# A decoder layer on eight cores: the tail cut in halves, row means taken out of the output matrix, two tables on ScalarE, and one reciprocal as a power on GpSimd

## The chip, the cores and the metric

The kernel runs on the 8 cores of one Trainium2 chip. Every core runs the same program on 512 tokens (256 that come before its own, and its own 256), in fp32, and no core waits for another. The metric is the device time of the slowest core in microseconds (us), lower is better. Names: PE is TensorE, DVE is VectorE, ACT is ScalarE, POOL is GpSimd, SP is SyncE, whose queue issues all transfers.

## The reference, cut to what matters

```python
def _layernorm(x, axis=-1, eps=1e-05):
    m = jnp.mean(x, axis=axis, keepdims=True)
    v = jnp.var(x, axis=axis, keepdims=True)
    return (x - m) / jnp.sqrt(v + eps)
...
    def _L0_attn_ref(x, Wr, Wk, Wv, Wg, Wo, time_decay, time_first, tm_k, tm_v, tm_r, tm_g, ln_w, ln_b):
...
        xx = jnp.concatenate([x[:, 1:2, :], x[:, :-1, :]], axis=1) - x
...
        r = xr @ Wr.T
        k = xk @ Wk.T
        v = xv @ Wv.T
        g = jax.nn.sigmoid(xg @ Wg.T)
...
                kv = k_t[..., :, None] * v_t[..., None, :]
                o = jnp.einsum('bhi,bhij->bhj', r_t, S + u[None, :, :, None] * kv)
                S = w[None, :, :, None] * S + kv
...
        y = o * g @ Wo.T
        mu = jnp.mean(y, axis=-1, keepdims=True)
        var = jnp.mean((y - mu) ** 2, axis=-1, keepdims=True)
        return (y - mu) * jax.lax.rsqrt(var + EPS) * ln_w + ln_b

    def _L0_xattn_ref(B, T, C, w, u, k, v):
...
                y = (A * p + E * vt) / (A * q + E)
...
    def _L0_ffn_ref(x, base_w, base_b, router_w, router_b, lora_A, lora_B):
...
        result = jnp.einsum('bsd,od->bso', x, base_w) + base_b
        logits = jnp.einsum('bsd,ed->bse', x, router_w) + router_b
...
        top_vals, top_idx = jax.lax.top_k(probs, 2)
...
        mid = jnp.einsum('nd,edr->ner', xf, lora_A)
        mid = mid * gate[:, :, None]
        lora_out = jnp.einsum('ner,erd->nd', mid, lora_B)
        return result + SCALING * lora_out.reshape(b, s, d_out)
    x = x + _L0_attn_ref(_layernorm(x, axis=-1), ...)
    x = x + _L0_xattn_ref(4, 512, 512, L0_xattn_w, L0_xattn_u, _layernorm(x, axis=-1), ctx_2048)
    x = x + _L0_ffn_ref(_layernorm(x, axis=-1), ...)
```

## The kernel before

A core works on four tiles of 128 tokens: tiles 0 and 1 are the half before its own (only their states are kept), tiles 2 and 3 are its own and give the output. There are no loops on the chip. Each engine runs a list of steps written out in the source, in order, and semaphores order the engines among themselves.

Four stages follow one another. From the start to about 42 us come the loads, the first norm and the four projections of tiles 0 and 1 (`project`). From 42 to 132 us come the four projections of tiles 2 and 3, the attention of all four tiles (`head_sums`, `chunk_states`, `read_states` on PE, the products and sums around them on POOL, DVE and ACT) and the output projections (`output_projection`, four, into the PSUM banks `bk`). Then comes the tail, for tiles 2 and 3: the norm of `y` (statistics by `row_stats`, `moments`, `add_eps` on DVE, the inverse root by `inverse_root` on POOL, `centre` and `attention_residual` on DVE), the second norm, the keys in channel layout in `bk` (`add_table`, `add_kn`), and the scan over tokens. For the scan ACT takes the exponentials (`later_exp`, `own_logs`, `own_exp`, after the `clamp` on DVE), POOL multiplies by the context (`later_terms`, `own_term`), DVE runs the scans of q and p (`scan_sums`), then `denominator`, `reciprocal` and `quotient`; POOL adds the `numerator`. The quotient `yv` is added to the residual twice: by PE in token layout for the norm and the output (`add_x1`, `add_wkv`), and by DVE in channel layout (`transpose_x1`, `x2_to_channels`) as the weights of `lora_down` and `ffn_base`. `router` on DVE is a chain of small steps on 8 columns; `ffn_lora` closes a tile on PE, `result` adds on DVE, and SP stores.

`inverse_root` (L375) is the one place where a power is taken: a tensor_tensor on POOL with the operation pow and exponent -0.5, on one column. `centre_lora` (L477, POOL) takes the column means out of the lora matrix before `lora_down`; its means come from `sum_lora` on PE and `fetch_mean_a` on ACT. `keep_warm` (L880) stands for matmuls whose output nobody reads, placed in the waits of the tail; there are 31 of them. The position tables `ktab` are made on POOL (`position_tables`, 3 steps near 13 to 20 us; `position_table`, one step per own tile).

Of the kernel before, what the change touches and what calls it, by code (L numbers as in the profile page):

```python
# [21 lines left out]
P = 128  # L22
# [31 lines left out]
ROUTE = 11  # L54
# [4 lines left out]
for _n, _w in (("ident", P), ("heads", P), ("iota_n", L + 1), ("iota_r", L), ("chunk", Q), ("expert", NE),  # L59
               ("carry", 1), ("before", T), ("left", T), ("steps", T)):  # L60
    CST[_n] = (_at, _at + _w)
    _at += _w
# [4 lines left out]
def constants(half):  # L67
# [12 lines left out]
    put("left", (T - 1 - np.arange(T))[None])  # L80
# [12 lines left out]
def decoder_layer(nc, x, ctxT, wrT, wkT, wvT, wgT, woT, baseT, loraA, loraB, params, lnw, lnb, baseb, routb, cst,  # L93
                  out):
    with ExitStack() as ctx:
# [22 lines left out]
        def late(n, shape):  # L118
# [9 lines left out]
        rb_sb = sb("rb_sb", [P, NE])  # L128
        nlam = sb("nlam", [P, KT])
# [3 lines left out]
        wneg, nwp, ew, cbias = (sb(n, [P, KT]) for n in ("wneg", "nwp", "ew", "cbias"))  # L133
# [28 lines left out]
        mhalf = sb("mhalf", [P, 1])  # L162
# [4 lines left out]
        growth = vctx  # L167
# [35 lines left out]
        warm_ready, zeroed, tab_pool, tab_dve, tab_act, scan_tab, xdecay_tab = (sem(n) for n in (  # L203
            "warm_ready", "zeroed", "tab_pool", "tab_dve", "tab_act", "scan_tab", "xdecay_tab"))
# [22 lines left out]
        y_full, cen_ready, x1_ready, kn_ready, knT_full, kp_ready, ol_ready, dc_ready = (sem(n) for n in (  # L227
            "y_full", "cen_ready", "x1_ready", "kn_ready", "knT_full", "kp_ready", "ol_ready", "dc_ready"))
# [4 lines left out]
        x1T_full, x2_full, x2_ready, bias_ready, x2T_ready, fixed = (sem(n) for n in (  # L233
            "x1T_full", "x2_full", "x2_ready", "bias_ready", "x2T_ready", "fixed"))
# [17 lines left out]
        place = lambda k, n: main(n) if k == 3 else n  # L252
        tile = lambda ap, w: ap.rearrange("p (n s) -> p n s", s=w)
# [12 lines left out]
        def _(sp):  # L266
# [3 lines left out]
            def load_ctx(s):  # L270

                after(sp, ev_ready, TT * s)
                sp.wait_ge(tab_pool, 3)
                sp.dma_start(vctx[:], ctxT[s]).then_inc(ctx_ld[s], 16)
# [56 lines left out]
            load_weight("r")  # L331
            load_x(3)
            load_positions()
            load_weight("k")
            load_x(2)
            load_lnb()
            load_lnw()
            load_weight("v")
            load_wo()
            load_weight("g")  # L340
            load_up()
            load_ctx(PREFIX)
            load_ffn_bias()
            load_ctx(MAIN)
            load_lora()
            load_base()
# [8 lines left out]
        def _(pool):  # L355
            tt, ts = pool.tensor_tensor, pool.tensor_scalar

            def zeros():

                pool.memset(mhalf[:], -0.5).then_inc(zeroed, 1)  # L360
                pool.memset(bdk[:], 0.0).then_inc(zeroed, 1)
                pool.memset(bdr[:], 0.0).then_inc(zeroed, 1)
# [8 lines left out]
            def inverse_root(k, n):  # L371

                pool.wait_ge(zeroed, 3)
# [3 lines left out]
            def by_rate(dst, tokens, rate):  # L377

                shape = [P, dst.shape[1], KT, P]
                tokens = tokens.rearrange("p (t w) -> p t w", w=P).unsqueeze(2).broadcast_to(shape)  # L380
                tt(dst, tokens, rate[:, :].unsqueeze(1).unsqueeze(3).broadcast_to(shape), ALU.mult).then_inc(tab_pool, 1)

            def position_tables():

                pool.wait_ge(pos_ld, 16)
                pool.wait_ge(tab_dve, 4)
                by_rate(ktab[:], con["left"], wneg)
                by_rate(growth[:], con["before"], nwp)
                pool.wait_ge(tab_pool, 2)
                tt(ktab[:], ktab[:], growth[:], ALU.add).then_inc(tab_pool, 1)  # L390

            def position_table(n):

                m = main(n)

                pool.wait_ge(kp_ready, m + 1)
                by_rate(ktab[:, m:m + 1], con["steps"][:, m * P:(m + 1) * P], nwp)
# [66 lines left out]
            def numerator(n):  # L464
                pool.wait_ge(cv_ready, main(n) + 1)
                pool.wait_ge(p_ready, main(n) + 1)
                tt(ownv[:, n % 2], pq[n % 2][:, 1, :, 0:P], ownv[:, n % 2], ALU.add).then_inc(num_ready, 1)
# [20 lines left out]
            position_tables()  # L488
            decayed_queries(0)
            decayed_queries(1)  # L490
            decayed_keys(0)
            product(0, 0)
            product(0, 1)
            product(0, 2)
            add_ln_bias(0)
            inverse_root(0, 2)
            inverse_root(0, 3)
            product(0, 3)
            add(0, 1)
            decayed_keys(1)  # L500
            add_ln_bias(1)
            product(0, 4)
            add_ln_bias(2)
            shift_difference(2)
            shift_difference(3)
            product(1, 0)
            product(1, 1)
            add(0, 2)
            product(1, 2)
            add(0, 3)  # L510
            product(1, 3)
            add(0, 4)
            product(1, 4)
            add(1, 1)
            add_ln_bias(3)
            add(1, 2)
            decayed_keys(2)
            product(2, 0)
            decayed_queries(2)
            add(1, 3)  # L520
            product(2, 1)
            inverse_root(1, 0)
            ones_matrix()
            product(2, 2)
            decayed_keys(3)
            product(2, 3)
            product(2, 4)
            inverse_root(2, 0)
            add(1, 4)
            add(2, 1)  # L530
            add(2, 2)
            product(3, 0)
            product(3, 1)
            decayed_queries(3)
            later_terms(0)
            inverse_root(1, 1)
            product(3, 2)
            inverse_root(2, 1)
            add(2, 3)
            product(3, 3)  # L540
            add(2, 4)
            add(3, 1)
            product(3, 4)
            later_terms(1)
            add(3, 2)
            position_table(2)
# [5 lines left out]
            position_table(3)  # L552
# [3 lines left out]
            numerator(2)  # L556
            later_terms(3)
            own_term(3)
            numerator(3)
            centre_lora()  # L560
            add_ffn_bias(2)
            inverse_root(3, 2)
            inverse_root(3, 3)
            correct(2)
# [5 lines left out]
        def _(act):  # L570
            fn = act.activation

            def decay_exp():
                act.wait_ge(p_ld, 16)
                fn(nlam[:], pp["td"], ACT.Exp).then_inc(tab_act, 1)

            def tables():
                act.wait_ge(c_ld, 16)
                act.wait_ge(tab_dve, 5)
# [4 lines left out]
                fn(ew[:], wneg[:], ACT.Exp).then_inc(tab_act, 1)  # L584

# [76 lines left out]
            def keys(n):  # L662
                act.wait_ge(zeroed, 3)
# [51 lines left out]
            def own_logs(n):  # L715

                act.wait_ge(tab_dve, 4)
# [9 lines left out]
            def fetch_x2(n):  # L727
# [3 lines left out]
                act.copy(x_sb[:, n, :], bk[n % 2][:]).then_inc(x2_ready, 1)  # L731

# [22 lines left out]

            def router_exp(n):
# [900 lines left out]
```

## Time and profile before

| | |
|---|---|
| median of 3 runs | 172.61 us (172.33 to 172.86) |
| profiled execution, device time | 172.19 us |
| span of the slowest core in it | 170.3 us (cores 168.8 to 170.3) |
| busy PE, DVE, POOL, ACT | 158.4, 138.5, 111.4, 96.2 us |
| chain that ended last, by engine | PE 47%, DVE 28%, issue 11%, POOL 6% |

The device time is 1.89 us above the span, which runs from the first to the last instruction of the core. Busy shares are means over stages with different limits, so the stages are to be read apart. A busy time of PE has modelled ends; two instructions that overlap in the pipeline are both counted from their start.

### The profile page before, as it was taken

How to read it: one execution, taken by the hardware profiler on the slowest of the kernel's cores; microseconds unless marked ns; L12 is line 12 of the kernel's file. 1: busy time of each engine (PE TensorE's matmuls, PEld its weight loads, DVE VectorE, ACT ScalarE, POOL GpSimd, SP SyncE). 2: the span in 40 equal slices, each digit the busy share in tenths (PEclk: the TensorE clock that was granted, in tenths of full speed). 3: DMA queues.
4: the chain of work that ended last, by engine and by line, in shares of the span. 5: the costliest groups of instructions: out<-in, count | busy, mean ns of one | idle time of the engine just before them, and what ended most of it. 6: DMA issues, size and time to landing. Idle time of an engine off the chain costs nothing.

```text
span 170.3 us, 2629 instructions; the slowest of 8 cores (168.8 to 170.3 us)
## 1 busy us (share of the span) xinstructions
PE 158.4 (93%) x808; PEld 123.2 (72%) x808; DVE 138.5 (81%) x236; ACT 96.2 (56%) x245; POOL 111.4 (65%) x114
## 2 busy tenths in 40 slices
PE   7399999999999999999999999899999799999792
PEld 7298888777999788758976867689763557885550
DVE  1569948592699948979889996999998899999672
ACT  0511389999839987257979997874200346300240
POOL 8208628799819862959988499396871478591252
PEclk9969999999999999999999999999999999999999
DMA  5799982000000000000017000000064000000003
GB/s 151 230 316 332 309 304 94 0 4 0 0 4 2 0 0 4 0 0 0 2 34 213 4 0 2 0 0 4 15 222 198 0 4 0 0 0 0 2 4 123
DMA packets 3614, 10.97 MB, mean 64 GB/s; under 512 B 656, under 2 KB 1296, under 8 KB 2832
## 3 DMA queue, kind: packets, MB, share of 16 engines
q1 hardware_dynamic: 3600, 10.80, 19.8%
q8 instruction: 6, 0.10, 0.2%
q14 instruction: 8, 0.07, 0.1%
HBM read 10.28 MB, written 0.52 MB: 63 GB/s over the span
## 4 chain that ended last, share of the span: by engine, by line
PE 47%; DVE 28%; issue 11%; POOL 6%; DMA 3%; ACT 2%; DVEq 1%; POOLq 1%; SPq 0%; ACTq 0%
PE pj L899 24%; PE st L924 5%; PE hs L911 5%; PE bk L949 4%; DVE xnT L1383 4%; PE st L938 4%; DVE states L1300 4%; DMA x_sb<-x 3%; DVE mix_sb L1245 2%; DVE st_bn L1204 2%; DVE turned L1306 2%; POOL prod L441 2%; DVE w_v L1373 2%; DVE norm L1224 2%; PE hs L874 2%
## 5 line engine op out<-in xcount | busy, mean ns | idle before, releaser
L441 POOL TENSOR_TENSOR prod<-rT,kd 128x512 f32<-128x512 f32 (+6 forms) x28 | 26.0, 943 | 13.7 <-ACT kd L651 6.6
L1245 DVE SCALAR_TENSOR_TENSOR mix_sb<-xx,par,xnT 128x256 f32<-128x256 f32 x32 | 27.1, 906 | 2.9 <-PE pj L899 2.9
L651 ACT ACTIVATE kd<-kT,wpow 128x16 f32<-128x16 f32 (+5 forms) x96 | 24.1, 336 | 1.3 <-POOL prod L441 1.2
L1300 DVE TENSOR_TENSOR_SCAN states<-wscan,states 128x544 f32<-128x544 f32 x16 | 22.5, 1436 | 2.7 <-ACT states L688 2.6
L450 POOL TENSOR_TENSOR oT<-oT,muls 128x448 f32<-128x448 f32 (+6 forms) x28 | 22.3, 796 | 1.9 <-DVE muls L1291 0.5
L375 POOL TENSOR_TENSOR rstd<-var,mhalf 128x1 f32<-128x1 f32 x14 | 8.6, 615 | 18.3 <-DVE var L1213 11.5
L938 PEld LDWEIGHTS st<-states,bdr 128*128 128x128 f32 x128 | 17.3, 191 | 3.7 <-issue 3.3
L938 PE MATMUL st<-states,bdr 128*128 128x128 f32 x128 | 18.2, 290 | 0.8 <-issue 0.4
L911 PE MATMUL hs<-prod,cc 128*128 128x512 f32 (+1 forms) x40 | 17.7, 550 | 0.0
L924 PEld LDWEIGHTS st<-vexp,bdk 128*128 128x128 f32 x128 | 15.5, 192 | 1.8 <-issue 1.6
L924 PE MATMUL st<-vexp,bdk 128*128 128x128 f32 x128 | 16.0, 275 | 0.0
L688 ACT COPY states<-st 128x512 f32<-128x512 f32 x16 | 9.2, 587 | 10.8 <-PE st L924 10.7
L899 PE MATMUL pj<-mix_sb,w_g 128*128 128x256 f32 x64 | 14.8, 379 | 0.0
L899 PE MATMUL pj<-mix_sb,w_k 128*128 128x256 f32 x64 | 14.5, 380 | 0.0
L899 PE MATMUL pj<-mix_sb,w_v 128*128 128x256 f32 x64 | 14.5, 379 | 0.0
L949 PE MATMUL bk<-w_o,oT 128*128 128x512 f32 x32 | 14.4, 595 | 0.0
L899 PE MATMUL pj<-mix_sb,w_r 128*128 128x256 f32 x64 | 14.3, 379 | 0.0
L899 PEld LDWEIGHTS pj<-mix_sb,w_g 128*128 128x128 f32 x64 | 11.9, 190 | 2.8 <-issue 1.4
L899 PEld LDWEIGHTS pj<-mix_sb,w_k 128*128 128x128 f32 x64 | 11.9, 190 | 2.1 <-issue 0.5
L899 PEld LDWEIGHTS pj<-mix_sb,w_v 128*128 128x128 f32 x64 | 12.0, 190 | 2.0 <-issue 0.5
L899 PEld LDWEIGHTS pj<-mix_sb,w_r 128*128 128x128 f32 x64 | 11.9, 190 | 1.5
L1306 DVE STREAM_TRANSPOSE turned<-st 128x512 f32<-128x512 f32 x16 | 11.1, 700 | 2.1 <-PE st L938 2.0
(141 smaller groups left out, 301.4 us busy)
## 6 DMA issues: line engine op xcount, KB each, us to landing
x_sb<-x SPq DMA_DIRECT2D x4, 256.0 KB, 6.3
w_r<-wrT SPq DMA_DIRECT2D x1, 1024.0 KB, 8.0
w_k<-wkT SPq DMA_DIRECT2D x1, 1024.0 KB, 11.5
w_v<-wvT SPq DMA_DIRECT2D x1, 1024.0 KB, 16.1
w_o<-woT SPq DMA_DIRECT2D x1, 1024.0 KB, 18.6
w_g<-wgT SPq DMA_DIRECT2D x1, 1024.0 KB, 20.4
vctx<-ctxT SPq DMA_DIRECT2D x2, 512.0 KB, 4.9
w_r<-baseT SPq DMA_DIRECT2D x1, 1024.0 KB, 7.5
```

The costliest lines, as they stand in the source:

```text
L441: ins = tt(tile(prod[:, k % RING, a:z], L - d), chunks(rT[:, at(n)])[:, :, d:L], src, ALU.mult)
L450: tt(o[:, :, d:L], o[:, :, d:L], tile(muls[:, mul_ring(n, j) % RING, a:z], L - d), ALU.add).then_inc(added, 1)
L651: ins = fn(tile(kd[:, k % 2, a + c * w:a + c * w + w], L - d), tile(kT[:, at(n), c, :], L)[:, :, 0:L - d], ACT.Copy, scale=by)
L688: act.copy(states[n % 2][:, c, :, 1:NX], st[c % BANKS][:, :].rearrange("p (n j) -> p j n", j=D)).then_inc(sd_ready, 1)
L899: ins = pe.matmul(pj[u][:, c * T:(c + 1) * T], cols(w_sb[n][:, k, :], U * u + c), src[:, k, :], start=(k == 0), stop=(k == KT - 1))
L911: pe.matmul(hs[k % 2][:, 0:w], heads, prod[:, k % RING, 0:w], start=True, stop=True).then_inc(sum_done, 1)
L924: ins = pe.matmul(st[c % BANKS][:, g * P:(g + 1) * P], bdk[:, c * GT + g, :], vexp[:, c * GT + g], start=True, stop=True)
L938: ins = pe.matmul(st4[c % BANKS][:, g], bdr[:, c * GT + g, :], states[n % 2][:, c, :, Q * g:Q * g + Q], start=True, stop=True)
L949: ins = pe.matmul(bk[n % 2][:], oT[:, n % 2, k, :], w_sb["o"][:, k, :], start=(k == 0), stop=(k == KT - 1))
L1245: stt(mixes[n][:, c, :], xx[:, c, :], pp["tm_" + n][:, c:c + 1], xnT[:, c, 1:T + 1], ALU.mult, ALU.add).then_inc(mix_ready[n], 1)
L1300: dve.tensor_tensor_scan(rows, wscan[:, c, :], rows, 0.0, ALU.mult, ALU.add).then_inc(s_ready, 1)
L1306: dve.transpose(by_turn[:, c], st4[c % BANKS].rearrange("p g j q -> p q g j")).then_inc(turn_ready, 1)
```

## The change

The order of all five lists is new. The steps themselves change as follows.

- Output matrix centred: DVE sums the rows of `w_o` (`row_sums_wo`), ACT subtracts their means from it (`centre_wo`, four steps). The projection then has mean zero over channels, so the norm of `y` needs only its mean square: ACT squares `y` with a running sum (`squares`), DVE scales that (`mean_square`), and `scale_y` takes the place of `centre`. `row_stats`, `moments` and `add_eps` of that norm go.
- Tables on ScalarE: ACT makes `ktab` (`prefix_positions`, `prefix_table`, `main_table`); POOL's five table steps go.
- Tail in halves: for tile 3 the scans, the denominator, the reciprocal, the quotient and what PE does with them are cut into two halves of 256 columns (`parts`, `channels`).
- `x2_to_channels` on DVE goes. For tile 2 PE adds the quotient onto the transposed residual (`add_wkv_transposed`) and ACT copies the sum out (`fetch_x2T`). For tile 3 ACT copies the transposed residual (`fetch_x1T`), PE multiplies it ahead of the quotient (`first_share`) and adds the quotient's part by halves (`lora_share`, `base_share`).
- The reciprocal of tile 2 moves from DVE to POOL, as a power of minus one over 512 columns.
- All `keep_warm` of the tail go. Two small steps of `router` become one.

```diff
-            def reciprocal(n):
-                dve.wait_ge(den_ready, main(n) + 1)
-                dve.reciprocal(flat(den[:, n % 2]), flat(den[:, n % 2])).then_inc(rec_ready, 1)
...
+            def reciprocal(n, p):
+                d = flat(den[:, n % 2, channels(n, p)])
+                pool.wait_ge(den_ready, part(n, p) + 1)
+                tt(d, d, mone[:, :].broadcast_to([P, d.shape[1]]), ALU.pow).then_inc(rec_ready, 1)
...
+            def centre_wo(k):
+                act.wait_ge(wo_means, 1)
+                fn(w_sb["o"][:, k], w_sb["o"][:, k], ACT.Identity, bias=wo_mean[:, k:k + 1]).then_inc(wo_ready, 1)
+            def squares(n):
...
+                fn(norm[:, n % 2, :], bk[n % 2][:], ACT.Square, accum_out=sq[:, n:n + 1]).then_inc(sq_ready, 1)
...
+            def fetch_x1T(n):
+                act.wait_ge(x1T_full, main(n) + 1)
+                act.copy(x2T[:, n % 2], by_channel(hs[n % 2][:, :])).then_inc(x1T_ready, 1)
...
+            def first_share(n):
...
+                pe.wait_ge(centred, 1)
...
+                for k in range(KT):
+                    pe.matmul(st[n % 2][:, 0:P + NE], x2T[:, n % 2, k, :], a_sb[:, k, :], start=(k == 0), stop=False)
+                for k in range(KT):
+                    pe.matmul(pj[n % 2][:], x2T[:, n % 2, k, :], w_sb["base"][:, k, :], start=(k == 0), stop=False)
...
             own_term(2)
-            numerator(2)
+            numerator(2, 0)
+            reciprocal(2, 0)
+            centre_lora()
             later_terms(3)
...
-            keep_warm(12)
-            keep_warm(1)
```

The tail on POOL, before, from the context product of tile 2 (L457) over the inverse root, own term (L462) and numerator (L467) of tile 2 to the same of tile 3 and the lora matrix (L477):

```order
L457 TENSOR_TENSOR ekv<-ekv,vctx 128x4x128
L375 TENSOR_TENSOR rstd<-var,mhalf 128x1
L462 TENSOR_TENSOR w_g<-mix_sb,vctx 128x512
L467 TENSOR_TENSOR w_g<-w_k,w_g 128x512
L457 TENSOR_TENSOR ekv<-ekv,vctx 128x4x128
L462 TENSOR_TENSOR w_g<-mix_sb,vctx 128x512
L467 TENSOR_TENSOR w_g<-w_v,w_g 128x512
L477 TENSOR_TENSOR a_sb<-a_sb,kT 128x544
```

The same place now (L455 is the power, on the denominators, which lie in `xnT`):

```order
L439 TENSOR_TENSOR ekv<-ekv,vctx 128x4x128
L379 TENSOR_TENSOR rstd<-var,mhalf 128x1
L444 TENSOR_TENSOR w_g<-mix_sb,vctx 128x512
L450 TENSOR_TENSOR w_g<-w_k,w_g 128x512
L455 TENSOR_TENSOR xnT<-xnT,mone 128x512
L465 TENSOR_TENSOR a_sb<-a_sb,kT 128x544
L439 TENSOR_TENSOR ekv<-ekv,vctx 128x4x128
L444 TENSOR_TENSOR w_g<-mix_sb,vctx 128x512
```

The power and the lora matrix now stand ahead of tile 3's context product and own term.

The tail on DVE, before, from the denominator of tile 2 (L1379) over its reciprocal (L1383) and quotient (L1388) to tile 3's scan of p:

```order
L1379 TENSOR_TENSOR xnT<-w_k,mix_sb 128x512
L1383 RECIPROCAL xnT<-xnT 128x512
L1388 TENSOR_TENSOR w_g<-w_g,xnT 128x512
L1363 COPY ekv<-w_k 128x8
L1344 TENSOR_SCALAR mix_sb<-mix_sb 128x512
L1373 SCALAR_TENSOR_TENSOR w_v<-xdecay,ekv 128x516
```

And now, from the same denominator (L1468) to the first half of tile 3's reciprocal (L1473):

```order
L1468 TENSOR_TENSOR xnT<-w_k,mix_sb 128x512
L1431 TENSOR_SCALAR mix_sb<-mix_sb 128x512
L1479 TENSOR_TENSOR w_g<-w_g,xnT 128x512
L1461 SCALAR_TENSOR_TENSOR w_v<-xdecay,ekv 128x258 x2
L1284 BN_STATS st_bn<-bk 128x6
L1288 BN_AGGR mv<-st_bn 128x2
L1293 TENSOR_SCALAR var<-mv 128x1
L1468 TENSOR_TENSOR xnT<-w_v,mix_sb 128x256
L1473 RECIPROCAL xnT<-xnT 128x256
```

The quotient of tile 2 (L1479) now waits for POOL, and all of tile 3's scans stand behind it.

The tail on PE, before, from the last keys (L967) to the first product with the base matrix (L1028); L880 are the `keep_warm`:

```order
L967 MATMUL bk<-cc,norm 128x128 x4
L880 MATMUL st<-cc 128x128 x7
L975 MATMUL bk<-x_sb,cc 128x512
L880 MATMUL st<-cc 128x128
L981 MATMUL bk<-cc,w_g 128x128 x4
L865 MATMUL hs<-cc,x_sb 128x128 x4
L996 MATMUL pj<-a_sb,kT 128x136 x4
L880 MATMUL st<-cc 128x128 x13
L1017 MATMUL st<-a_sb,xx 128x136 x4
L1028 MATMUL pj<-w_r,xx 128x512 x4
```

And now, from the last keys (L1011) over `add_wkv` of tile 2 (L1026) and `first_share` of tile 3 (L1082, L1084) to `lora_down` of tile 2 (L1068):

```order
L1011 MATMUL bk<-cc,norm 128x128 x4
L1035 MATMUL hs<-cc,x_sb 128x128 x4
L1019 MATMUL bk<-x_sb,cc 128x512
L1035 MATMUL hs<-cc,x_sb 128x128 x4
L1019 MATMUL bk<-x_sb,cc 128x512
L1026 MATMUL bk<-cc,w_g 128x128 x4
L1082 MATMUL st<-a_sb,xx 128x136 x4
L1084 MATMUL pj<-w_r,xx 128x512 x4
L1040 MATMUL hs<-w_g,cc 128x512
L1068 MATMUL st<-a_sb,xx 128x136 x4
```

Nothing stands on PE any more between the last keys and the quotient but the four steps on the residual, and behind the quotient's `add_wkv` all the work of the third norm and the feed-forward part remains.

## Rows read from the trace of the kernel before

**Rows 1.** Spans and granted TensorE clock of two cores.

```profile
core 0: 170.3 us, clock 0.990
core 1: 169.3 us, clock 1.000
```

**Rows 2.** Busy time by stretch: us, PE, PEld, DVE, ACT, POOL, PEclk, DMA, GB/s.

```profile
6.20:8.50 2.30, 1.35 (x8) 1.16 (x9) 1.36 (x3) 0.94 (x3) 0.56 (x1) 0.79 0.93 255
8.50:10.00 1.50, 1.50 (x9) 1.50 (x8) 0.26 (x2) 0.84 (x3) 0.00 (x0) 0.50 0.97 307
10.00:11.70 1.70, 1.70 (x12) 1.70 (x12) 1.64 (x5) 0.00 (x0) 0.00 (x0) 0.72 0.97 272
...
42.00:132.20 90.20, 87.56 (x467) 68.23 (x465) 80.52 (x121) 59.77 (x151) 62.66 (x68) 1.00 0.09 33
132.20:146.00 13.80, 12.26 (x60) 7.89 (x59) 12.90 (x21) 6.12 (x15) 9.55 (x8) 1.00 0.00 1
146.00:170.30 24.30, 19.55 (x107) 13.29 (x105) 18.22 (x46) 5.11 (x13) 11.31 (x9) 1.00 0.07 23
```

**Rows 3.** Timeline, a small product and the tail: start us, us, engine, line, operation.

```profile
101.57 0.34 POOL L441 TENSOR_TENSOR prod<-rT,kd 128x64 f32<-128x64 f32 x1
...
132.56 0.69 DVE L1204 BATCH_NORM_STATS2 st_bn<-bk 128x6 f32<-128x512 f32 x1
...
136.43 1.23 DVE L1373 TENSOR_TENSOR_SCAN w_k<-xdecay,ekv 128x516 f32<-128x516 f32 x1 [0.53 <-ACT ekv L713]
136.44 2.19 POOL L457 TENSOR_TENSOR ekv<-ekv,vctx 128x512 f32<-128x512 f32 x1 [1.08 <-ACT ekv L713]
...
139.34 1.46 POOL L375 TENSOR_TENSOR rstd<-var,mhalf 128x1 f32<-128x1 f32 x1 [0.70 <-DVE var L1213]
...
140.77 1.46 POOL L462 TENSOR_TENSOR w_g<-mix_sb,vctx 128x512 f32<-128x512 f32 x1
...
141.13 3.35 DVE L1383 RECIPROCAL xnT<-xnT 128x512 f32<-128x512 f32 x1
...
142.31 1.19 POOL L467 TENSOR_TENSOR w_g<-w_k,w_g 128x512 f32<-128x512 f32 x1
...
144.52 1.17 DVE L1388 TENSOR_TENSOR w_g<-w_g,xnT 128x512 f32<-128x512 f32 x1
```

**Rows 4.** Groups of POOL by shape: count, busy us, mean ns of one, idle before.

```profile
L375 POOL TENSOR_TENSOR rstd<-var,mhalf 128x1 f32<-128x1 f32 x14 | 8.6, 616 | 17.6 <-DVE var L1213 10.7 <-ACT norm L754 6.8
...
L467 POOL TENSOR_TENSOR w_g<-w_k,w_g 128x512 f32<-128x512 f32 x1 | 1.2, 1188 | 0.1
```

**Rows 5.** The power's line alone: shortest, median and longest in ns, first and last start.

```profile
L375 POOL TENSOR_TENSOR rstd<-var,mhalf x14: 549/550/1455, 4.9 to 160.8; 128x1 f32<-128x1 f32 x14
```

**Rows 6.** Timeline of PE, ACT and POOL around the feed-forward part, columns as in rows 3.

```profile
146.12 0.63 ACT L725 ACTIVATE mix_sb<-mix_sb 128x512 f32<-128x512 f32 x1 [1.27 <-DVE mix_sb L1344]
146.15 1.06 PE L981 MATMUL bk<-cc,w_g 128*128 128x128 f32 x8
...
148.67 0.28 ACT L737 ACTIVATE kT<-pj 128x136 f32<-128x136 f32 x1 [1.44 <-PE pj L996]
148.85 0.58 ACT L731 COPY x_sb<-bk 128x512 f32<-128x512 f32 x1
149.52 2.27 POOL L477 TENSOR_TENSOR a_sb<-a_sb,kT 128x544 f32<-128x544 f32 x1
...
151.88 1.17 PE L1017 MATMUL st<-a_sb,xx 128*128 128x136 f32 x8 [0.41 <-issue]
...
152.89 3.60 PE L1028 MATMUL pj<-w_r,xx 128*128 128x512 f32 x8
```

**Rows 7.** Timeline of the end of the span, columns as in rows 3.

```profile
165.96 1.10 PE L1037 MATMUL pj<-w_v 128*128 128x512 f32 x2
167.18 0.88 DVE L1439 SCALAR_TENSOR_TENSOR x_sb<-pj,rstd,x_sb 128x256 f32<-128x256 f32 x2 [1.53 <-POOL x_sb L473]
```

**Rows 8.** Groups of DVE: count, busy us, mean ns of one, idle before.

```profile
L1350 DVE TENSOR_REDUCE sums<-ekv 128x8 f32<-128x1024 f32 x2 | 2.4, 1190 | 0.0
```

More of the change, by code:

```diff
@@ L53 @@
 RING = 3
-ROUTE = 11
+ROUTE = 10
 CST = {}
@@ L59 @@
 for _n, _w in (("ident", P), ("heads", P), ("iota_n", L + 1), ("iota_r", L), ("chunk", Q), ("expert", NE),
-               ("carry", 1), ("before", T), ("left", T), ("steps", T)):
+               ("carry", 1), ("before", T), ("steps", T)):
     CST[_n] = (_at, _at + _w)
@@ L252, in decoder_layer @@
         place = lambda k, n: main(n) if k == 3 else n
+        last = TILES - 1
+        parts = lambda n: 2 if n == last else 1
+        part = lambda n, p: main(n) + p
+        channels = lambda n, p: slice(KT // 2 * p, KT // 2 * (p + 1)) if n == last else slice(0, KT)
         tile = lambda ap, w: ap.rearrange("p (n s) -> p n s", s=w)
@@ L371, in inverse_root @@
             def inverse_root(k, n):
-                pool.wait_ge(zeroed, 3)
+                pool.wait_ge(zeroed, 4)
                 pool.wait_ge(var_ready[k], place(k, n) + 1)
                 tt(rstd[k][:, n:n + 1], var[k][:, n:n + 1], mhalf[:], ALU.pow).then_inc(rstd_ready[k], 1)
[L377 to L397, printed above, removed]
             def shift_difference(n):
@@ L514, in _ @@
+            add_ln_bias(2)
             add(1, 1)
-            add_ln_bias(3)
[L516 to L524, printed above, removed]
+            add(1, 2)
+            add(1, 3)
+            product(2, 0)
+            add(1, 4)
+            decayed_queries(2)
+            product(2, 1)
+            decayed_keys(2)
@@ L584, in tables, with prefix_positions, prefix_table, main_table @@
                 fn(ew[:], wneg[:], ACT.Exp).then_inc(tab_act, 1)
+            def prefix_positions():
+                act.wait_ge(pos_ld, 16)
+                act.wait_ge(tab_dve, 8)
+                for c in range(KT):
+                    fn(ktab[:, :, c, :], by_tiles(con["before"]), ACT.Identity, scale=turns[:, c:c + 1],
+                       bias=offset[:, c:c + 1]).then_inc(positions_ready, 1)
+            def prefix_table():
+                for c in range(KT):
+                    act.wait_ge(positions_ready, c + 1)
+                    fn(ktab[:, :, c, :], ktab[:, :, c, :], ACT.Copy, scale=rate[:, c:c + 1]).then_inc(ktab_ready, 1)
+            def main_table(n):
+                act.wait_ge(kp_ready, n - TT + 1)
+                for c in range(KT):
+                    ins = fn(ktab[:, n % TT, c, :], con["steps"][:, n % TT * P:(n % TT + 1) * P], ACT.Copy,
+                             scale=nwp[:, c:c + 1])
+                ins.then_inc(main_tab, 1)
             def scan_tables():
@@ L975, in add_x1, with add_wkv @@
                 pe.matmul(bk[n % 2][:], ident, x_sb[:, n, :], start=True, stop=False)
-            def add_wkv(n):
-                pe.wait_ge(yT_ready, main(n) + 1)
-                for c in range(KT):
+            def add_wkv(n, p):
+                pe.wait_ge(yT_ready, part(n, p) + 1)
+                of = channels(n, p)
+                for c in range(of.start, of.stop):
                     ins = pe.matmul(cols(bk[n % 2], c), yv[:, n % 2, c, :], ident, start=False, stop=(c == KT - 1))
-                ins.then_inc(x2_full, 1)
+                if p + 1 == parts(n):
+                    ins.then_inc(x2_full, 1)
             def transpose_x1(n):
@@ L987, in transpose_x1, with add_wkv_transposed @@
                 pe.wait_ge(mul_done, SLOTS * TILES)
-                transposes(hs[n % 2], [cols(x_sb[:, n, :], c) for c in range(KT)]).then_inc(x1T_full, 1)
+                for k in range(KT):
+                    ins = pe.matmul(cols(hs[n % 2], k), cols(x_sb[:, n, :], k), ident, start=(k == 0), stop=(n == last and k == KT - 1))
+                ins.then_inc(x1T_full, 1)
+            def add_wkv_transposed(n):
+                pe.wait_ge(yT_ready, part(n, 0) + 1)
+                pe.matmul(hs[n % 2][:], ident, flat(yv[:, n % 2]), start=False, stop=True).then_inc(x2T_full, 1)
             def sum_lora():
@@ L1566, in _ @@
             gate(3)
-            row_stats(1, 2)
-            moments(1, 2)
-            add_eps(1, 2)
-            centre(2)
+            prefix_sums(0)
+            mean_square(2)
+            scale_y(2)
             attention_residual(2)
```

531 lines of the change are left out of this document (287 added, 244 removed).

## The prediction

> **What bounds the kernel now.** I read the cores first: they agree within 1%, and core 0, the slowest, has a span of 170.3 us [rows 1]; its device time was 172.19 us, so 1.89 us lie around the span. Then the busy time by stretch [rows 2]. From 42.0 to 132.2 us PE is busy for 87.56 of 90.20 us, at full clock: the middle is bound by PE, and an order of steps that keeps the same PE work can win at most 2.65 us there. From 132.2 us on it is different: PE's work there includes 31 idle matmuls of `keep_warm`, and DVE is busy for 12.90 of 13.80 us up to 146 us. Last the tail in order of time [rows 3]: DVE's reciprocal of tile 2 takes 3.35 us (141.13 to 144.48), and its quotient starts at 144.52. From there 25.8 us are left to the end of the span. The reader is to see in these rows that POOL, too, is on the way: the numerator of tile 2 ends at 143.50, behind an inverse root that waited 0.70 us and took 1.46 us beside DVE.
>
> **The change part by part.** I make the sum on the span of the profiled execution.
>
> *Start and middle.* POOL loses five table steps and DVE three small statistics for each of four tiles; ACT gains 8 + 8 + 4 + 4 steps (tables, `centre_wo`, `squares`). ACT is busy for only 59.77 of 90.20 us in the middle [rows 2], so most of its new work fits. But PE is the bound, and its work stays. The gain lies between 2.65 us (no idle time of PE left) and a loss of about 2 us where an evacuation that PE waits for now stands behind a new ACT step. I take a gain of 0.5 us. The two sums of 1.19 us each [rows 8] that move from the middle to the tail on DVE take the place of the `row_stats` (0.69 us [rows 3]), moments and added eps that go there: even.
>
> *Tail, up to the numerator.* DVE now makes the statistics of tile 3's second norm ahead of the scan of q, not behind it. So POOL's inverse root finds its operand when the context product ends: 0.55 us in place of 0.70 + 1.46 us, 1.6 us gained. The numerator of tile 2 ends at 143.50 - 1.6 = 141.9.
>
> *The power.* Then POOL takes the power over 128x512; call its time X. The trace has a power only on one column: 0.55 us [rows 5]. A step of two operands takes 1.19 us on 512 columns [rows 4] and 0.34 us on 64 [rows 3]; a straight line through the two gives 0.22 us for one column (estimate). So the first column of the power costs 0.33 us more than that of a product. From below: this excess is paid once, X = 1.19 + 0.33 = 1.5 us. From above: it is paid for every column, X = 512 x 0.33 = 169 us. The two rows are equally near, one in its operation and one in its size, and I know no reason to believe either end: a power is a long chain of dependent steps, so one column shows mostly its delay, and a loop hides part of it. I take the geometric middle, **X = 16 us**, and keep both ends for the range.
>
> The Trainium skill, GPSIMD Engine Reference, section 7, says that a dependent fp32 step costs 4 cycles, and section 3.1 that longer loop bodies run about 3 operations per cycle. As an estimate by that page: 0.33 us are 396 cycles at its 1.2 GHz, some 99 steps, which at 3 per cycle are 33 cycles a column, 14 us for 512; the forecast below would be 183.4 us. No row here shows the loop itself.
>
> *Behind the power.* Everything of tile 2 and 3 waits for it. On DVE `quotient` of tile 2 waits, with all of tile 3's scans, denominators and reciprocals queued behind; on POOL `centre_lora` and tile 3's context product and own term; on PE `add_wkv` of tile 2, and behind it `first_share` and the rest. Only the four steps on the residual stand ahead. What is left on PE behind it, by the rows: 30 passes of 512 columns at 3.60/8 = 0.45 us, 13.5 us; three groups of 136 columns at 1.17 us, 3.5 us [rows 6]; two `add_wkv` at 1.06 us, 2.1 us; ACT's copy of `fetch_x2T` between them, 0.6 us by L731 [rows 6]; two small transposes, 0.6 us. Together 20.3 us. Ahead of it the quotient, 0.9 us (1.17 in [rows 3] beside POOL, which is free of two-operand work here for part of it). Behind it 3.2 us from the end of the last `ffn_lora` (167.06) to the end of the span [rows 7]. DVE's path to the first half of tile 3's quotient (two half scans, statistics, two half reciprocals at 3.35/2, 9.2 us in all) arrives just when PE wants it, after 9.3 us: hidden, but with no room. `centre_lora` (1.3 us alone, 2.27 beside a scan [rows 6]) ends about when `add_wkv` does.
>
> *The clock.* With X at 16 us PE has nothing to do for over 10 us, and no `keep_warm` fills it. Early in this trace, after idle stretches of about a microsecond each, the granted clock goes to 0.79, 0.50 (that is 1.2 GHz) and 0.72 before it is 1.00 again [rows 2]; that is 0.21 x 2.30 + 0.50 x 1.50 + 0.28 x 1.70 = 1.7 us of PE's work. I add 1.7 us once; it can be more.
>
> Sum: 141.9 - 0.5 + X + 0.9 + 20.3 + 3.2 + 1.7 = 167.5 + X. With X = 16 us a span of 183.5 us, and 1.9 us around it: **185.4 us** device time. Against the profiled execution's 172.19 us this is 8% slower; against the median of 172.61 us about the same.
>
> **The rivals.** *The power costs what a product costs (faster).* With X = 1.5 us the quotient is early, and PE waits for `centre_lora` in its stead. In the trace its mean waits for `sum_lora` on PE until 148.67 us; now `sum_lora` runs long before, and the mean waits for ACT's list: tile 3's exponent ends at 146.75 [rows 6], 1.6 us earlier now, with one copy (0.58) more ahead of it, then 0.28 us: 146.0. Then 1.3 us for `centre_lora`, 19.2 us of PE (20.3 without the first `add_wkv`), 3.2 us, less 0.5: 169.2 us, device time 171.1 us, 0.6% faster than the profiled execution; 172.8 us if the clock falls in the waits that are left. For it speaks that all other two-operand steps on POOL cost alike per column. Against it speaks the 0.55 us for a single column. It decides from the other side: faster where X is below 4.5 us (2.8 us with a fall of the clock), as 167.5 + X then passes 170.3. [...]
>
> *The delay of a column is hidden little or not at all.* Two columns in flight make X 85 us and the time 254 us; none overlapped 169 us and 338 us. For it speaks the size of the excess, 0.33 us; against it that a loop over 512 columns offers much to overlap.
>
> *The middle turns against the change.* If ACT's new steps make PE wait by 2 us and X is small, the result is 173.6 us, about 1% slower, with the same trace of the tail. POOL's and DVE's smaller load there speaks against it.
>
> **How the numbers follow.** A measurement here can tell a change of about 0.3% from none. Forecast (X from 6.6 to 46 us, 176 to 215 us): 0.60. Columns hardly overlapped (X above 46 us): 0.28. Power as cheap as a product: 0.09, of which 0.06 faster, 0.02 the same and 0.01 slower. The middle: 0.03, of which 0.01 the same. So faster 0.06, same 0.03, slower 0.91. The range must leave out no more than 0.2: below 176 us lie 0.12 (the cheap power and the middle); of the 0.28, about 0.08 lie above 290 us (X above 121 us). The range is 176 to 290 us.
>
> **What would show it.** The row of the power on 128x512, on POOL after the numerator of tile 2: X itself, and the quotient of tile 2 that starts right behind it. DVE and PE idle up to there, with POOL named as what ended the wait. PE's granted clock well below 1.00 in the stretch behind the wait. From the power's end to the span's end about 26 us. The numerator of tile 2 ending at 141.4 us, 2.1 us earlier than in the trace; PE's idle time between 42 us and the last output projection hardly changed. The prediction is wrong if the power takes under 4.5 us, or if its loop overlaps nothing.

## The result, and the profile after

The kernel after the change takes 253.16 us (median of 4 runs, 252.56 to 253.77), the kernel before 172.74 us (172.33 to 173.50) beside it: a ratio of 1.465, 95% interval 1.459 to 1.471. It is slower by 80.4 us. The forecast was 185.4 us: the sign was right, and the time lies inside the range, but the size was off by 68 us. Ratios, here and below, leave out executions in a second, slower state, in which the cores of one die show a lower clock and the kernel before takes up to 193 us.

The slowest and the fastest core of the profiled execution, span and granted clock (a bracket names the rows of the kernel before that the lines answer) [answers rows 1]:

```profile
core 3: 250.8 us, clock 0.836
...
core 7: 247.9 us, clock 0.835
```

All eight are late alike, so it is the program and not one core. Next the page's picture of the span in 40 slices, for PE and its clock, and the chain that ended last by engine:

```profile
PE   6799999999999999999999800000000000009884
...
PEclk9999999999999999999999985555555555556999
...
POOL 44%; PE 29%; issue 11%; ACT 6%; DVE 6%; DMA 1%; DVEq 0%; POOLq 0%; ACTq 0%
```

Before, POOL held 6% of the chain; now it holds 44%, and PE has a hole of 13 slices, in which its clock goes to half. The power's line alone has 33% of the chain. Two groups of the page name the hole (count, busy us, mean ns of one, idle before and what ended it) [answers rows 4 and 5]:

```profile
L455 POOL TENSOR_TENSOR xnT<-xnT,mone 128x512 f32<-128x512 f32 x1 | 81.9, 81947 | 0.0
...
L1479 DVE TENSOR_TENSOR w_g<-w_g,xnT 128x256 f32<-128x256 f32 (+1 forms) x3 | 2.5, 865 | 80.7 <-POOL xnT L455 80.7
```

One instruction, the power on 128x512, takes 81.95 us. DVE's quotient waits 80.7 us for it. The timeline of core 3 shows what lies on both sides (start us, us, engine, line, operation, idle before) [answers rows 3, 6 and 7]:

```profile
134.95 2.19 POOL L439 TENSOR_TENSOR ekv<-ekv,vctx 128x512 f32<-128x512 f32 x1 [1.72 <-ACT ekv L723]
...
137.11 0.72 POOL L379 TENSOR_TENSOR rstd<-var,mhalf 128x1 f32<-128x1 f32 x1
...
139.79 1.59 POOL L450 TENSOR_TENSOR w_g<-w_k,w_g 128x512 f32<-128x512 f32 x1
...
141.34 81.95 POOL L455 TENSOR_TENSOR xnT<-xnT,mone 128x512 f32<-128x512 f32 x1
...
223.26 1.33 POOL L465 TENSOR_TENSOR a_sb<-a_sb,kT 128x544 f32<-128x544 f32 x1
223.32 1.82 DVE L1479 TENSOR_TENSOR w_g<-w_g,xnT 128x512 f32<-128x512 f32 x1 [80.66 <-POOL xnT L455]
...
225.19 2.07 PE L1026 MATMUL bk<-cc,w_g 128*128 128x128 f32 x8 [81.34 <-DVE w_g L1479]
...
227.05 2.02 PE L1082 MATMUL st<-a_sb,xx 128*128 128x136 f32 x8
...
246.53 1.02 PE L1116 MATMUL pj<-w_v 128*128 128x512 f32 x2
247.66 0.88 DVE L1525 SCALAR_TENSOR_TENSOR x_sb<-pj,rstd,x_sb 128x256 f32<-128x256 f32 x2 [1.81 <-PE pj L1116]
```

The span is 141.34 + 81.95 + 27.5 us: the stretch ahead of the power, the power, and 27.5 us from its end (223.29) to the end of the span. The busy time by stretch on the same core says how fast PE is on the way (us, PE, PEld, DVE, ACT, POOL, PEclk, DMA, GB/s) [answers rows 2]:

```profile
42.00:131.00 89.00, 87.69 (x468) 68.51 (x467) 71.72 (x115) 70.84 (x178) 62.45 (x67) 1.00 0.10 28
...
146.00:222.00 76.00, 0.00 (x0) 0.00 (x0) 0.00 (x0) 0.00 (x0) 76.00 (x1) 0.51 0.00 0
222.00:226.00 4.00, 0.81 (x4) 0.81 (x5) 2.68 (x2) 0.00 (x0) 4.00 (x3) 0.50 0.00 0
226.00:230.00 4.00, 4.00 (x16) 3.48 (x16) 3.90 (x7) 0.00 (x0) 2.31 (x3) 0.50 0.00 0
230.00:235.00 5.00, 4.12 (x10) 1.56 (x10) 5.00 (x7) 0.59 (x1) 1.66 (x3) 0.98 0.00 0
```

From 42 us to the end of the output projections (131.0 us here, 132.2 before) PE is busy for all but 1.31 us, where 2.64 us were idle before. Behind the power it works at 1.2 GHz, half of full speed, up to about 230 us.

### The profile page after: what moved, and what is told of

It is laid out like the page before. It is cut to its first block, busy times and chain, and to the rows that moved or that the text cites. A ratio compares the mean times of both kernels' runs of the same rounds, so it can differ in the third digit from the quotient of the medians.

```text
span 250.8 us, 2588 instructions; the slowest of 8 cores (247.9 to 250.8 us)
## 1 busy us (share of the span) xinstructions
PE 158.6 (63%) x772; PEld 120.1 (48%) x772; DVE 125.3 (50%) x234; ACT 107.2 (43%) x275; POOL 184.0 (73%) x112
## 4 chain that ended last, share of the span: by engine, by line
POOL 44%; PE 29%; issue 11%; ACT 6%; DVE 6%; DMA 1%; DVEq 0%; POOLq 0%; ACTq 0%
POOL xnT L455 33%; PE pj L943 10%; PE st L982 5%; POOL prod L423 3%; PE st L968 3%; PE hs L955 3%; POOL oT L432 2%; ACT bdr L669 2%; PE pj L1084 2%; PE pj L1107 1%; PE bk L993 1%; ACT kd L661 1%; DMA x_sb<-x 1%; POOL kw L396 1%; POOL ekv L439 1%
## 5 line engine op out<-in xcount | busy, mean ns | idle before, releaser
L455 POOL TENSOR_TENSOR xnT<-xnT,mone 128x512 f32<-128x512 f32 x1 | 81.9, 81947 | 0.0
L1026 PE MATMUL bk<-cc,w_g 128*128 128x128 f32 x16 | 3.1, 358 | 81.3 <-DVE w_g L1479 81.3
L1479 DVE TENSOR_TENSOR w_g<-w_g,xnT 128x256 f32<-128x256 f32 (+1 forms) x3 | 2.5, 865 | 80.7 <-POOL xnT L455 80.7
L1026 PEld LDWEIGHTS bk<-cc,w_g 128*128 128x128 f32 x16 | 2.8, 259 | 82.2 <-DVE w_g L1479 82.2
L750 ACT COPY xx<-hs 128x512 f32<-128x512 f32 x1 | 0.6, 587 | 89.7 <-PE hs L1040 89.7
L423 POOL TENSOR_TENSOR prod<-rT,kd 128x512 f32<-128x512 f32 (+6 forms) x28 | 24.7, 894 | 16.5 <-issue 7.1
L1383 DVE TENSOR_TENSOR_SCAN states<-wscan,states 128x544 f32<-128x544 f32 x16 | 21.9, 1385 | 4.3 <-ACT states L698 4.2
L1328 DVE SCALAR_TENSOR_TENSOR mix_sb<-xx,par,xnT 128x256 f32<-128x256 f32 x32 | 18.5, 639 | 1.7 <-PE pj L943 1.6
L955 PE MATMUL hs<-prod,cc 128*128 128x512 f32 (+1 forms) x40 | 18.4, 554 | 0.8 <-DVE muls L1374 0.5
L392 POOL TENSOR_TENSOR x_sb<-x_sb,lnb_sb 128x512 f32<-128x512 f32 x4 | 5.0, 1272 | 16.7 <-DMA lnb_sb<-lnb 16.7
## 6 DMA issues: line engine op xcount, KB each, us to landing
w_g<-wgT SPq DMA_DIRECT2D x1, 1024.0 KB, 20.3
```

The lines of the kernel that those rows point to most:

```text
L423: ins = tt(tile(prod[:, k % RING, a:z], L - d), chunks(rT[:, at(n)])[:, :, d:L], src, ALU.mult)
L455: tt(d, d, mone[:, :].broadcast_to([P, d.shape[1]]), ALU.pow).then_inc(rec_ready, 1)
L955: pe.matmul(hs[k % 2][:, 0:w], heads, prod[:, k % RING, 0:w], start=True, stop=True).then_inc(sum_done, 1)
L1328: stt(mixes[n][:, c, :], xx[:, c, :], pp["tm_" + n][:, c:c + 1], xnT[:, c, 1:T + 1], ALU.mult, ALU.add).then_inc(mix_ready[n], 1)
L1383: dve.tensor_tensor_scan(rows, wscan[:, c, :], rows, 0.0, ALU.mult, ALU.add).then_inc(s_ready, 1)
```

## The experiments

Three theories of the power stood against each other: a price per column, a start price with cheap columns, and a price that hangs on the exponent. Two further questions were what the rest of the change is worth, and what the fall of the clock costs.

### The reciprocal of tile 2 back on DVE

Everything else of the change stays.

```diff
             numerator(2, 0)
-            reciprocal(2, 0)
...
             denominator(2, 0)
+            reciprocal(2, 0)
             clamp(3)
```

> The changed kernel with one part undone: the reciprocal of tile 2 is taken by DVE again, right after its denominator; everything else as in the change. Theory (the power alone made the loss, 81.95 us of it): the quotient no longer waits for POOL, DVE gives 3.35 us to the reciprocal, and PE then waits for centre_lora; device time 171 us, between 169.5 and 173. Rival (the new order or the new steps cost something of their own that the long wait only covers): over 174 us.

Measured: 170.80 us (170.49 to 171.30) against 172.55 us, ratio 0.990, interval 0.986 to 0.993. The same kernel once more, on another chip:

> The kernel after with tile 2's reciprocal on DVE once more, now beside the next kernel on one chip. If its gain of 1.0% is the kernel's: a ratio of 0.987 to 0.993 again. If it was the chip's: 0.997 to 1.003.

Measured: ratio 0.990 again (0.986 to 0.993). So the power alone makes the change slower, by 82 us, and all other edits together are worth 1.0%. The timeline of the first run's slowest core, 7, around the reciprocal:

```profile
140.72 3.35 DVE L1472 RECIPROCAL xnT<-xnT 128x512 f32<-128x512 f32 x1
...
144.26 0.68 DVE L1478 TENSOR_TENSOR w_g<-w_g,xnT 128x512 f32<-128x512 f32 x1
...
144.86 2.37 DVE L1460 TENSOR_TENSOR_SCAN w_v<-xdecay,ekv 128x258 f32<-128x258 f32 x2
144.92 0.27 ACT L755 ACTIVATE kT<-pj 128x136 f32<-128x136 f32 x1
145.00 1.16 PE L1025 MATMUL bk<-cc,w_g 128*128 128x128 f32 x8 [0.82 <-DVE w_g L1478]
145.26 1.42 POOL L465 TENSOR_TENSOR a_sb<-a_sb,kT 128x544 f32<-128x544 f32 x1 [3.54 <-ACT kT L755]
...
146.78 1.16 PE L1081 MATMUL st<-a_sb,xx 128*128 128x136 f32 x8 [0.62 <-issue]
...
153.38 0.69 DVE L1478 TENSOR_TENSOR w_g<-w_g,xnT 128x256 f32<-128x256 f32 x2
...
154.11 0.63 PE L1089 MATMUL st<-a_sb,w_g 128*128 128x136 f32 x4
```

What took 81.95 us on POOL is 3.35 us on DVE. The quotient takes 0.68 us here, with nothing on POOL beside it (before: 1.17 us [rows 3]). PE then waits 0.62 us, and `first_share` starts 0.10 us after `centre_lora` ends at 146.68: the wait that the first rival named. The last two lines, the quotient of tile 3 and the first product on it (`lora_share`), are needed further down.

### The power on fewer columns

DVE takes the reciprocal of the columns that the power leaves. One kernel with 256 columns, one with 64; the edit for 256:

```diff
-                d = flat(den[:, n % 2, channels(n, p)])
+                d = flat(den[:, n % 2, channels(n, p)])[:, 0:256]
...
+            def other_columns(n):
+                d = flat(den[:, n % 2])[:, 256:N]
+                dve.wait_ge(den_ready, part(n, 0) + 1)
+                dve.reciprocal(d, d).then_inc(rec_ready, 1)
...
-                dve.wait_ge(rec_ready, part(n, p) + 1)
+                dve.wait_ge(rec_ready, part(n, p) + 2)
...
             denominator(2, 0)
+            other_columns(2)
```

> The power takes 256 of tile 2's 512 columns, DVE's reciprocal the other 256. Theory (every column costs the same, 0.55 us for the first and (81.95 - 0.55)/511 = 0.159 us for each further one): the power takes 41.2 us, device time 212 to 213 us. Rival (most of the 82 us is paid once, at the first large power, whatever its size): the power stays near 80 us, device time near 250 us.

> The power takes 64 of tile 2's 512 columns, DVE's reciprocal the other 448. Theory: 0.55 + 63 x 0.159 = 10.6 us for the power, device time 181 to 184 us (DVE's 448 columns, 2.9 us, run beside it). Rival (paid once): near 80 us, device time near 250 us.

Measured: 212.24 us and 181.44 us (one run each), both as the theory had it. The power's line alone (shortest, median, longest ns; first and last start), with 256 columns:

```profile
L455 POOL TENSOR_TENSOR xnT<-xnT,mone x1: 41143/41143/41143, 141.4 to 141.4; 128x256 f32<-128x256 f32 x1
```

and with 64:

```profile
L455 POOL TENSOR_TENSOR xnT<-xnT,mone x1: 10539/10539/10539, 141.7 to 141.7; 128x64 f32<-128x64 f32 x1
```

From 64 to 256 columns it is (41.143 - 10.539) / 192 = 0.1594 us a column, from 256 to 512 it is (81.947 - 41.143) / 256 = 0.1594 us. A straight line with 0.34 us at its start: every column pays, none is cheap. One column by that line would take 0.50 us; the trace before has 0.55 us [rows 5]. From the end of the power to the end of the span it is 28.0 us (210.5 - 182.5) and 27.5 us (179.7 - 152.2), as in the kernel after: what lies behind is carried along whole. Nor does the price hang on the values: the eight cores, each with its own tokens, take 81.94 to 81.95 us for it in the kernel after.

### The power alone, in the kernel before

```diff
...
+            def power(n):
+                d = flat(den[:, n % 2])
+                pool.wait_ge(den_ready, main(n) + 1)
+                tt(d, d, mone[:, :].broadcast_to([P, N]), ALU.pow).then_inc(rec_ready, 1)
...
             numerator(2)
+            power(2)
...
-            reciprocal(2)
```

> The kernel before with one part of the change alone: the reciprocal of tile 2 goes to POOL as a power of minus one over 512 columns, after its numerator; nothing else moves. Theory: 82 us for the power, the quotient starts near 225.5 us instead of 144.5, tile 3's context product and own term are queued behind it on POOL (some 2 us more on the way), and PE's clock falls in the wait: device time 254 to 259 us. Rival (the loss comes from the power together with the new order): under 250 us or above 262 us.

Measured: 255.13 us (one run), inside the theory's range, and the same duration to the nanosecond:

```profile
L474 POOL TENSOR_TENSOR xnT<-xnT,powers x1: 81947/81947/81947, 143.5 to 143.5; 128x512 f32<-128x512 f32 x1
```

The price is not one of the halves or of the new order. The power ends at 225.4 us here, where DVE's reciprocal ended at 144.48 [rows 3]: 81.0 of the 82.6 us that this kernel loses.

### Another exponent

```diff
-                tt(d, d, mone[:, :].broadcast_to([P, d.shape[1]]), ALU.pow).then_inc(rec_ready, 1)
+                tt(d, d, mhalf[:, :].broadcast_to([P, d.shape[1]]), ALU.pow).then_inc(rec_ready, 1)
```

> The changed kernel with exponent -0.5 in place of -1 for tile 2's 512 columns, so tile 2's quotient has another value than the reference's; all else the same. Theory (the power's price does not depend on the exponent): 81.9 us again, device time 253 us. Rival (minus one is a dear case, and the inverse root that the kernel takes on single columns a cheap one): under 60 us, device time under 232 us.

Measured: 253.00 us, with this group of POOL:

```profile
L455 POOL TENSOR_TENSOR xnT<-xnT,mhalf 128x512 f32<-128x512 f32 x1 | 81.9, 81947 | 0.0
```

So minus one is not treated apart: the root costs the same, and the one-column row of the trace before, which is a root, was a fair sample of the operation. In every one of these kernels the exponent is a single column, read again for each column of the operand; a full operand of exponents was not tried, nor whether a division on POOL would have been cheaper.

### PE kept busy during the power

```diff
             add_x1(3)
+            keep_warm(350)
             add_wkv(2, 0)
```

> The changed kernel with 350 idle matmuls (128 columns, nobody reads them) on PE between the residual of tile 3 and the quotient of tile 2, some 75 us of work inside the 82 us wait; the power stays. It prices the clock. Theory (PE at 0.50 behind the wait costs time on the way): from the power's end to the span's end 25.5 us instead of 27.5, granted clock 1.00 behind it, device time 251 us. Rival (what is lost behind the wait is contention of POOL and DVE, not the clock): 27.5 us and 253 us still.

Measured: 251.30 us (one run), 1.9 us less than the kernel after and near the theory's 251 us. The stretches of its slowest core, 6, columns as above:

```profile
146.00:222.00 76.00, 76.00 (x683) 76.00 (x682) 0.00 (x0) 0.00 (x0) 76.00 (x1) 1.00 0.00 1
...
226.00:230.00 4.00, 4.00 (x17) 3.00 (x17) 3.93 (x6) 0.00 (x0) 2.31 (x3) 0.57 0.00 0
```

PE holds 1.00 through the power. Behind a wait of 3.2 us for the quotient the clock falls again on six of the eight cores, on this one in the stretch from 226 us; cores 0 and 3 stay at 1.00 from 222 to 235 us, behind the same wait. From the start of tile 2's quotient to the end of the span it is 25.9 us as a mean over the eight cores, and 27.0 us in the kernel after (the table below): the fall of the clock behind the power costs 1.1 us by the traces. The fall that is left in this run costs next to nothing, as all eight cores take 25.8 to 26.1 us. On the two at full clock PE waits instead, at `lora_share`, for DVE's quotient of tile 3; core 3:

```profile
234.53 0.73 PE L1090 MATMUL st<-a_sb,w_g 128*128 128x136 f32 x4 [1.33 <-DVE w_g L1480]
```

The six others come there 0.1 to 0.2 us later and without a wait. The rest of the 1.9 us is no more than the scatter of single runs (the four of the kernel after span 1.2 us).

### The lora matrix centred earlier, to take PE's last wait out

With the reciprocal on DVE, PE waits 0.62 us for `centre_lora`. ACT's copy of the means was put ahead of tile 3's exponent:

```diff
             fetch_x1T(3)
+            fetch_mean_a()
             own_exp(3)
-            fetch_mean_a()
```

> The kernel with DVE's reciprocal for tile 2, and on ACT the fetch of the lora matrix's means one step earlier, ahead of tile 3's own exponent. Theory: ACT waits there for the clamp that stands behind the reciprocal on DVE, so the means come 0.7 to 1.0 us earlier, centre_lora ends before PE has done add_wkv, and PE's wait of 0.62 us ahead of first_share goes: device time 170.3 us, 0.3 to 0.6 us less than without. Rival (PE's wait is taken over by the next one, the copy of tile 2's sum or the router): the same time within 0.2 us.

Measured: ratio 1.000 to the kernel before (0.997 to 1.004): the 1.0% is gone, which neither the theory nor the rival had forecast. A second kernel also reordered PE behind it:

```diff
-            transpose_mid(2)
             lora_share(3, 1)
             ffn_base(2)
-            ffn_lora(2)
-            transpose_mid(3)
+            transpose_mid(2)
             base_share(3, 1)
+            transpose_mid(3)
+            ffn_lora(2)
             ffn_lora(3)
```

> The same, and on PE the second lora share of tile 3 and the base product of tile 2 ahead of the transpose that waits for the router, with the two last ffn_lora at the end. Theory: PE's wait of 0.70 us for the router is filled, device time 169.8 us, 0.8 to 1.2 us less than the kernel with DVE's reciprocal alone. Rival (results and stores of tile 2 come 2 us later and the four stores then end late together): no gain over the kernel with the means first.

Measured: 1.001 (0.997 to 1.004), no gain from that order either. The timeline of the first of the two, core 7, shows what changed:

```profile
143.14 0.29 ACT L755 ACTIVATE kT<-pj 128x136 f32<-128x136 f32 x1
...
143.51 1.33 POOL L465 TENSOR_TENSOR a_sb<-a_sb,kT 128x544 f32<-128x544 f32 x1 [2.49 <-ACT kT L755]
143.56 1.83 DVE L1478 TENSOR_TENSOR w_g<-w_g,xnT 128x512 f32<-128x512 f32 x1
...
145.31 3.31 DVE L1460 TENSOR_TENSOR_SCAN w_v<-xdecay,ekv 128x258 f32<-128x258 f32 x2
145.44 1.16 PE L1025 MATMUL bk<-cc,w_g 128*128 128x128 f32 x8 [1.96 <-DVE w_g L1478]
...
146.44 1.09 PE L1081 MATMUL st<-a_sb,xx 128*128 128x136 f32 x8
...
154.78 0.69 DVE L1478 TENSOR_TENSOR w_g<-w_g,xnT 128x256 f32<-128x256 f32 x2
...
155.19 0.73 PE L1089 MATMUL st<-a_sb,w_g 128*128 128x136 f32 x4 [1.32 <-DVE w_g L1478]
```

The lora matrix is ready earlier, but POOL now works beside DVE's quotient, which takes 1.83 us in place of 0.68. PE's wait moved from `centre_lora` to the quotient, and `first_share` starts 2.88 us behind the quotient's start in place of 2.52: a loss of 0.4 us. More is lost further down. DVE's half scans (L1460) take 3.31 us in place of 2.37, so DVE starts tile 3's quotient 11.2 us behind tile 2's in place of 9.1, and PE waits 1.32 us for it at `lora_share` (L1089), where it did not wait before. A second suspect stands in the stretch that follows, a clock of 0.72 or 0.73 on cores 0, 1, 2 and 5; on core 0 (columns as above):

```profile
146.00:152.00 6.00, 6.00 (x23) 4.01 (x23) 5.90 (x7) 0.00 (x0) 3.04 (x3) 0.72 0.00 0
```

To tell the two apart, five matmuls that nobody reads were put into PE's wait:

```diff
             add_x1(3)
+            keep_warm(5)
             add_wkv(2, 0)
```

> e6_mean_first with five matmuls that nobody reads on PE ahead of add_wkv of tile 2, some 1.2 us, in its wait of 1.96 us. Contention theory: e6 lost its gain because centre_lora on POOL now starts with DVE's quotient of tile 2, which took 1.83 us in place of 0.68; the matmuls change nothing of that, so the time stays that of e6_mean_first, ratio 1.000. Clock theory: the fall of the clock to 0.72 of full speed in the stretch behind the wait (on two cores looked at) cost 0.28 x 6 = 1.7 us, the whole of the loss; with the wait filled the clock stays at 1.00 and the ratio is 0.990 or less.

Measured: 1.001 (0.998 to 1.003), on the chip on which the kernel with DVE's reciprocal alone had 0.990 the second time. The same stretch is at full clock on all eight cores now; core 0:

```profile
146.00:152.00 6.00, 6.00 (x26) 3.54 (x26) 5.90 (x7) 0.00 (x0) 3.15 (x3) 1.00 0.00 0
```

and core 7 still has the long quotient behind the start of `centre_lora`:

```profile
143.48 1.28 PE L923 MATMUL st<-cc 128*128 128x128 f32 x10
...
143.67 1.33 POOL L465 TENSOR_TENSOR a_sb<-a_sb,kT 128x544 f32<-128x544 f32 x1 [2.49 <-ACT kT L755]
143.73 1.83 DVE L1479 TENSOR_TENSOR w_g<-w_g,xnT 128x512 f32<-128x512 f32 x1
```

The clock theory falls: the clock came back and the time did not, since PE waits for DVE at `lora_share` on every core (1.24 to 1.33 us). The start and duration of tile 2's quotient, and the time from its start to the end of the span, as means over the eight cores of each trace:

| kernel | quotient starts | takes | from its start to the end |
|---|---|---|---|
| before | 143.8 | 1.17 | 25.8 |
| reciprocal on DVE (two traces) | 143.4, 143.3 | 0.68 | 24.8, 24.8 |
| means first | 143.5 | 1.83 | 25.9 |
| means first, PE warm | 143.4 | 1.83 | 26.1 |
| after | 222.8 | 1.82 | 27.0 |
| after, PE warm | 222.7 | 1.82 | 25.9 |

Behind the quotient's start "means first" lost 25.9 - 24.8 = 1.1 us; nothing ahead of it changed. The loss comes by DVE: 1.15 us more on the quotient and 0.94 us more on the half scans put `lora_share` 1.8 us later (11.63 us behind the quotient's start in place of 9.85), and PE's wait of 0.70 us for the router, which falls away, gives part of that back. The quotient's share is shown, since it is long only where a POOL step of two operands runs beside it. What lengthens the scans is not: POOL is at work beside them in both kernels. By the table, what the change is worth without its power is 1.4 us: 1.0 us behind the quotient's start and 0.4 us ahead of it.

## Why the prediction had the sign right and the size wrong

- **The step that failed is X, the power over 128x512.** It was taken as 16 us, the geometric middle of 1.5 and 169 us; it measured 81.95 us. The sum's form holds: ahead of the power 141.34 us, behind it 27.5, and 141.34 + 81.95 + 27.5 = 250.8 us. Had X been 82 us, the forecast's 167.5 + X would have given 249.5 us of span. That the rest comes within 1.3 us is in part luck, as the points below show. The reason for a low middle, "a loop hides part of it", hid far less than X = 16 us asks for: the excess of 0.33 us on one column is 0.158 us for each column of a long instruction (0.1594 less the 0.0019 us that a column of a two-operand step costs between 64 and 512 columns [rows 3, 4]), about half, where 16 us allow a tenth. Whether the other half is hidden by the loop or paid once is not shown; the power's line starts at 0.34 us, that of the two-operand steps at 0.22. The price is that of the second rival with two columns in flight, 85 us and 254 us, which was given the smaller chance. The upper bound stood on a row of the operation itself, the lower on another operation of the right size; the operation was the better witness.
- **The estimate from the Trainium skill** (GPSIMD Engine Reference, sections 7 and 3.1), 14 us for a chain overlapped to 3 operations per cycle, missed by nearly six times: 0.1594 us are 191 cycles a column at that page's 1.2 GHz, where the estimate had 33. The 2.6 cycles per element that the Trainium skill's section 3.1 states for a tensor_tensor are, as an estimate, 1.1 us for 512 columns; POOL's sum took 1.19 us [rows 4] and the power 81.95, so that figure was no price for the power.
- **The first rival** (as cheap as a product) fell with the row of the power. What it said of the rest was near: with the reciprocal off POOL the slowest core's span is 169.1 us in one trace and 168.8 in the other (169.2 forecast for a power of 1.5 us), and PE waits for `centre_lora`, which ends at 146.68 us (146.8 worked out, 147.3 less the 0.5 of the middle). The point from which it decides was put at 2.8 to 4.5 us; by an estimate from the means over cores, 249.7 - 81.95 + X passes the 169.6 us of before at X = 1.8 us, some nine columns; at 2.9 us if the 1.1 us that the clock costs are not paid.
- **Ahead of the power** the end of the numerator came out at 141.38 us, 141.4 forecast, but by other shares, so that the agreement is luck: the middle gave 1.3 us of PE's idle time back (0.5 forecast, and the idle time was to hardly change), the tail 0.8 us (1.6 forecast). These shares compare core 0 before with core 3 after; as means over the eight cores PE's idle time in the middle falls from 1.9 to 1.1 us, and the output projections end 1.0 us earlier. The inverse root did find its operand (0.72 us, no wait). But the context product before it still takes 2.19 us, the own term behind it waits 0.40 us for ACT, and the numerator itself takes 1.59 us in place of 1.19 [rows 4].
- **Behind the power** 27.5 us against 26.1. The quotient was put at 0.9 us because POOL would be free for part of it; it took 1.82, with `centre_lora` on POOL from its start and the context product behind. PE took 22.4 us from the start of `add_wkv` to the end of the last `ffn_lora`, against 20.3 + 1.7 for the clock. The end took 3.25 us, 3.2 forecast. DVE's path to tile 3's quotient, "hidden, but with no room", took 9.4 us from the end of tile 2's (9.2 forecast), and stayed hidden because PE at half clock came later still; with the clock kept up PE waits 1.33 us for it.
- **The clock** was named as a cost and priced at 1.7 us; it costs 1.1 us by the traces with PE kept warm.
- **The third rival**, a middle that turns against the change, did not come: the stretch got shorter (131.0 for 132.2 us).

## What to carry to other kernels

Price an operation that the trace shows only at one column by that column, until a run at two widths says otherwise: two runs, at 64 and 256 columns, give this price to a per cent. When an element-wise step is moved to a free engine, ask for its slope there, and not for the free time: POOL had room for a two-operand sum of 1.19 us, and the power takes 69 times as long. And where two engines work on two-operand steps at the same time, releasing one earlier can lengthen the other, so an earlier operand is a gain only if its step does not land beside the critical one.

## What the runs showed of the hardware

- A power on GpSimd costs 0.34 us and 0.1594 us for each fp32 column of 128 partitions, in a straight line from 64 to 512 columns with exponent -1; exponent -0.5 costs the same at 512, and the eight cores with their different values agree within 0.01 us. DVE's reciprocal of the same 128x512 takes 3.35 us.
- DVE's product of two operands on 128x512 takes 0.68 us with POOL free, 1.17 us in the kernel before, where POOL's context product runs beside its first half (the row below, of core 0, against the quotient's start at 144.52 [rows 3]), and 1.83 us where POOL's sum of 544 columns starts with it and the context product follows. The Trainium skill, GPSIMD Engine Reference, section 1, says that GpSimd shares its SBUF interfaces with VectorE, and that DVE instructions with two SBUF inputs contend; these three durations agree with it.

```profile
143.96 1.18 POOL L457 TENSOR_TENSOR ekv<-ekv,vctx 128x512 f32<-128x512 f32 x1 [0.47 <-ACT ekv L713]
```

- The clock stood at 0.50 when PE came back from 81 us without work, which is 1.2 GHz, and a group of eight small matmuls then took 2.07 us, where the same group takes 1.16 us at 1.00.
